# A reordered mixing stage, early fills of the routing table and a finer wait for the first expert tile

## Chip and metric

The kernel runs on one core of a Trainium2 chip. The metric is the device time of one execution in microseconds (us).

## The reference

It is one layer over 64 sequences of 32 rows of 256 channels (2048 rows, "tokens") in three parts, each behind a layer norm and each added to `x`:

```
x = x + cross_attention(layernorm(x), ctx_1024)      # 16 heads of 16, 257 context rows
x = x + rwkv(layernorm(x))
x = x + experts(layernorm(x))

def rwkv(x):
    h = rmsnorm(x) * ln1_w ; sh = shift(h)            # shift: the row before, 0 for the first
    k, v, r = mix_k(h, sh) @ W_key, mix_v(h, sh) @ W_value, sigmoid(mix_r(h, sh) @ W_recept)
    # over the 32 rows:  out = (a + e^(u+k) v) / (b + e^(u+k)),  a = ew a + e^k v,  b = ew b + e^k
    x = x + (r * out) @ W_out                         # time mix
    h = rmsnorm(x) * ln2_w ; sh = shift(h)
    return x + sigmoid(mix_r2(h, sh) @ W_recept2) * (relu(mix_k2(h, sh) @ W_key2)**2 @ W_value2)   # channel mix

def experts(x):                                       # 8 experts of 256 -> 1024 -> 256
    gate = softmax(x @ w_gate.T) ; take the best 2
    return sum over the 2 of gate * (gelu(x @ W1[e] + b1[e]) @ W2[e] + b2[e])
```

## The kernel before

**Numbers.** Most products run in three 16-bit passes: an operand is split into a high part (ScalarE copies it to f16) and a low part (POOL or VectorE subtracts the high part). So each operand costs a copy and a subtraction before TensorE may use it, and each product is three (`PASSES`, `product`).

**Stages.** Every engine has its program written out by hand; semaphores join them, and an engine runs its program strictly in order. The attention loops over 16 tiles of 128 rows (`attention_tiles`), 8 units each; in a unit ScalarE waits for TensorE's transposes ahead of `pt_high` (L1438). Then comes the mixing stage (`rwkv_pool`, `rwkv_scalar`, `rwkv_vector`, `rwkv_tensor`), then the experts (`moe_*`).

**The mixing stage** works on four chunks of 512 rows in six steps: step `s` runs the time mix of chunk `s` (`tm`), the channel mix of chunk `s-1` (`cm`), the routing of chunk `s-2` (`rt`) and prepares chunk `s+1` (`nx`). In a step TensorE runs, in this order: the attention's output projection of the next chunk (`wo`), the transposes for routing, the gate product of the channel mix (`r2`, into PSUM banks 6 and 7), eight key products (`key`), with the choice of experts (`choose`, 24 small 16-bit products) after the sixth, the transposes of the next chunk (`first_rows`), the values (`rows_out(5, ...)`, 96 products), the output product of the time mix, four of six projections (`kvr`), the transposes of the second norm, the last two projections, and the counts (`takers`).

Around it: for each of the eight keys ScalarE runs ReLU, square and high part (L468, L472, L476) and POOL the low part; both go round three buffers. VectorE runs the four mixes of the channel mix (L671) in one buffer of two halves, so the second pair waits for POOL's split of the first; then the recurrence (`wkv`) for each half of the channels: two scans, a reciprocal and the ratio; between the halves `front`, the residual and statistics of the next chunk. POOL computes the reciprocal roots by a power (L308, L404, L408). Small POOL subtractions share line L298 (`minus`).

**Routing.** Each row's two places are counted (`gates`, `places`) and the row is scattered by POOL with indirect DMAs, eight per chunk (L345), into `routed`, a table in device memory with a region of 2304 rows per expert. Steps 3 and 4 scatter chunks 0 and 1 (`scatter(s-3, ...)`); the last two chunks are scattered at the end. Expert tiles take 256 rows, so a region's last tile reaches past the rows in use: SyncE writes 256 rows of zeros there, one DMA for each expert, once the counts are known (L922). Only then, and when all scatters have landed, does it load the first two tiles. POOL splits the expert weights, from expert 7 down to 0 (`split_w1`, `split_w2`, L319 to L321), the first pair in the last steps of the mixing stage. TensorE's expert program for tile `j` starts with the transposes of tile `j+1`. There are 23 tiles.

SyncE also fills the table of results with 5888 KB once, after its last context load (L1196).

## Time and profile before

| | us |
|---|---|
| median of 3 runs | 1185.0 (1183.71 to 1185.56) |
| the profiled execution | 1184.5 |
| its span, first to last instruction | 1182.7 |
| TensorE products busy | 951.8 (80%) |
| VectorE busy | 711.4 (60%) |
| ScalarE busy | 556.1 (47%) |
| POOL busy | 718.4 (61%) |

PE is TensorE's product side, PEld its weight loads, DVE VectorE, ACT ScalarE, SP SyncE. The granted clock is in shares of 2.4 GHz. A share over the whole span averages stages with different limits; the stages are read one by one.

### The profile page before, as it was taken

The page shows a single profiled execution, that of the slowest core. Times are in us where ns is not written, and L with a number is a line of the kernel's source. Part 1 is how long each engine was busy: PE and PEld are TensorE (multiplying, and loading weights), DVE is VectorE, ACT ScalarE, POOL GpSimd, SP SyncE. Part 2 cuts the span into 40 slices and gives each one's busy share as a digit, 9 for nine tenths or more (in the row PEclk, how much of TensorE's full clock was granted, in tenths as well). Part 3 has the DMA queues.
Part 4 walks back from the last instruction along what each step waited for, and adds up shares of the span by engine and source line. Part 5 has one row for each costly group of instructions (what it writes and reads, how often), then busy time and mean ns, then how long its engine had stood idle before and what let it go on. Part 6 is the DMA issues. An engine that isn't in the chain of part 4 may idle for free.

```text
span 1182.7 us, 27576 instructions
## 1 busy us (share of the span) xinstructions
PE 951.8 (80%) x9101; PEld 718.7 (61%) x9102; DVE 711.4 (60%) x1444; ACT 556.1 (47%) x1186; POOL 718.4 (61%) x1025
## 2 busy tenths in 40 slices
PE   4656999999999999985587969656417999999994
PEld 3334677777777777763244636343305888888883
DVE  5423677777777777763849396862373663633343
ACT  0322566666666666652246463615104545454541
POOL 8389766666666666670226261664869999700495
PEclk9887899999999999997797989877657999999997
DMA  8000011111111111520000000210244555321325
GB/s 287 0 19 19 28 40 40 36 45 36 37 43 36 37 43 36 171 61 1 0 1 0 1 1 1 72 36 1 72 151 145 171 154 143 109 67 44 107 75 165
DMA packets 61194, 74.79 MB, mean 63 GB/s; under 512 B 4192, under 2 KB 54496, under 8 KB 60896
## 3 DMA queue, kind: packets, MB, share of 16 engines
q1 hardware_dynamic: 53728, 49.07, 13.9%
q0 software_dynamic: 7424, 25.17, 6.6%
q8 instruction: 25, 0.41, 0.1%
q14 instruction: 17, 0.14, 0.0%
HBM read 53.78 MB, written 20.45 MB: 63 GB/s over the span
## 4 chain that ended last, share of the span: by engine, by line
PE 62%; POOL 14%; DVE 9%; issue 6%; ACT 6%; DMA 1%; SPq 1%; DVEq 0%; POOLq 0%; ACTq 0%
PE PS L729 11%; PE PS L1168 10%; PE PS L1184 9%; PE PS L1665 6%; PE PS L1636 6%; PE PS L1653 6%; PE PS L1626 5%; PE PS L1680 4%; POOL arena L298 3%; POOL routed L345 1%; PE PS L1684 1%; DVE arena L1553 1%; PE PS L1594 1%; ACT arena L1438 1%; PE PS L1616 1%
## 5 line engine op out<-in xcount | busy, mean ns | idle before, releaser
L729 PE MATMUL PS<-arena 128*128 128x256 f16 (+2 forms) x1248 | 205.9, 331 | 49.4 <-POOL arena L298 41.6
L729 PEld LDWEIGHTS PS<-arena 128*128 128x128 f16 x1248 | 124.7, 106 | 128.9 <-POOL arena L298 44.1
L1438 ACT ACTIVATE arena<-PS 128x640 f16<-128x640 f32 x128 | 90.1, 704 | 185.1 <-PE PS L1684 185.1
L1130 DVE TENSOR_TENSOR arena<-arena 128x1024 f16<-128x1024 f32 x46 | 95.0, 2077 | 105.2 <-ACT arena L1026 105.2
L1534 DVE SCALAR_TENSOR_TENSOR arena<-PS,arena 128x640 f16<-128x640 f32 x128 | 105.4, 823 | 75.8 <-ACT arena L1438 75.8
L298 POOL TENSOR_TENSOR arena<-arena 128x512 f16<-128x512 f32 (+1 forms) x64 | 78.9, 1247 | 93.7 <-ACT arena L548 31.5
L1168 PE MATMUL PS<-arena 128*128 x1104 | 124.6, 273 | 11.2 <-issue 10.5
L1184 PE MATMUL PS<-arena 128*128 128x256 f16 x1104 | 126.4, 275 | 1.3 <-DVE arena L1113 0.7
L1168 PEld LDWEIGHTS PS<-arena 128*128 128x128 f16 x1104 | 105.9, 98 | 29.9 <-issue 17.2
L1563 DVE TENSOR_REDUCE arena<-PS 128x2 f32<-128x514 f32 x128 | 88.5, 692 | 55.9 <-PE PS L1653 55.9
L1184 PEld LDWEIGHTS PS<-arena 128*128 x1104 | 107.1, 99 | 17.2 <-issue 3.3
L1636 PE MATMUL PS<-arena 128*128 128x256 f16 x768 | 107.8, 278 | 6.7 <-DVE arena L1521 6.7
L1626 PE MATMUL PS<-arena 128*128 128x257 f16 x768 | 109.6, 279 | 1.4 <-ACT arena L1417 1.4
L1665 PEld LDWEIGHTS PS<-arena 128*128 128x128 f16 x2304 | 78.5, 98 | 49.4 <-issue 46.4
L1458 ACT ACTIVATE arena<-PS,arena 128x257 f32<-128x257 f32 x256 | 107.0, 474 | 1.1 <-DVE arena L1563 1.0
L1653 PE MATMUL PS<-arena 64*128 64x257 f32 x512 | 91.7, 436 | 9.6 <-POOL arena L1328 9.1
L1665 PE MATMUL PS<-arena 128*128 128x65 f16 x2304 | 93.6, 195 | 5.3 <-DVE arena L1534 2.5
L1033 ACT ACTIVATE arena<-PS,arena 128x256 f32<-128x256 f32 x184 | 76.8, 472 | 43.0 <-PE PS L1184 41.4
L1340 POOL TENSOR_SCALAR arena<-arena 128x128 f16<-128x128 f32 x128 | 38.4, 300 | 91.2 <-DVE arena L1544 88.7
L978 POOL DMA_INDIRECT arena<-returned,arena x32 | 35.5, 1109 | 88.2 <-issue 88.0
L1636 PEld LDWEIGHTS PS<-arena 128*128 128x128 f16 x768 | 75.1, 99 | 21.7 <-DVE arena L1521 11.2
L1680 PE MATMUL PS<-arena 128*128 128x128 f32 x512 | 84.1, 288 | 0.0
(228 smaller groups left out, 1763.4 us busy)
## 6 DMA issues: line engine op xcount, KB each, us to landing
arena<-in_ctx_t SPq DMA_DIRECT2D x64, 257.0 KB, 2.8
arena<-in_w POOLq DMA_DIRECT2D x16, 1024.0 KB, 6.2
returned<-arena SPq DMA_DIRECT2D x1, 5888.0 KB, 24.1
arena<-routed SPq DMA_DIRECT2D x23, 256.0 KB, 2.8
returned<-arena SPq DMA_DIRECT2D x23, 256.0 KB, 2.2
arena<-in_b SPq DMA_DIRECT2D x23, 128.0 KB, 3.2
arena<-in_w_all SPq DMA_DIRECT2D x1, 2312.0 KB, 12.7
arena<-in_x SPq DMA_DIRECT2D x4, 512.0 KB, 7.6
```

What stands on the lines that cost most here:

```text
L298: return g.tensor_tensor(out, a, b, ALU.subtract)
L729: ins = te.matmul(out, lhs(a), rhs(b), start=n == 0, stop=n == last)
L1168: ins = te.matmul(PS[:, 5 + par, D * u:D * (u + 1)], hid16[:, par, f, a, P * u:P * (u + 1)], weights(e, b, W2_AT + (2 * f + b) * D, D), st ...
L1184: ins = te.matmul(PS[:, 1 + f // 2, RT * (f % 2):RT * (f % 2 + 1)], weights(e, a, (2 * k + a) * FF + P * f, P), x16[:, par, k, b], start=m ...
L1438: s.activation(PT[:, HI], PS[:, 6:8].rearrange("p a n -> p (a n)")[:, 0:5 * P], ACT.Copy, scale=P_SCALE).then_inc(pt_hi, 1)
L1458: ins = s.activation(Pr[:, j, h], PS[:, 2 * j + h, 0:SK], ACT.Exp, bias=nm[:, j, h:h + 1])
L1534: v.scalar_tensor_tensor(PT[:, LO], PS[:, 6:8].rearrange("p a n -> p (a n)")[:, 0:5 * P], P_SCALE, PT[:, HI], ALU.mult, ALU.subtract).then ...
L1626: ins = te.matmul(PS[:, 4, 0:SK], W16[:, k, a, WK + P * j:WK + P * (j + 1)], ctx16[:, par, k, b, 0:SK], start=m == 0, stop=m == 5)
L1636: ins = te.matmul(PS[:, 5, 0:D], ctx16[:, par, k, a, P * j:P * (j + 1)], W16[:, k, b, WV:WV + D], start=m == 0, stop=m == 5)
L1653: ins = te.matmul(PS[:, 2 * j + h, 0:SK], Qbd[heads, b // 2, j, b % 2], Kt[heads, b % 2, j, 0:SK], start=True, stop=True)
L1665: ins = te.matmul(PS[:, 2 * (1 - j), OUT0 + 65 * h:OUT0 + 65 * (h + 1)], lhs, rhs, start=m == 0, stop=m == len(terms) - 1)
L1680: te.transpose(PS[:, 6, P * (2 * h + k):P * (2 * h + k + 1)], Pr[:, j, h, P * k:P * (k + 1)], ident)
```

## The change

1. The mixing stage gets a new order on all four engines. TensorE puts the choice after the third key, the values of tile 0 ahead of the next chunk's transposes, those of tiles 1 and 2 behind them, and those of tile 3 behind the output product; two projections come before and four behind the transposes of the second norm. In step 0 two projections come ahead of the output product. In step 4 the values run beside the keys, by key, into four banks. `wkv` is cut in `wkv_below` (clamp, product, first scan) and `wkv_ratio`. The second pair of mixes goes to the buffer `top`. The time mix ends before the channel mix on VectorE (`time_end`, `channel_end`). The clamp of `eu` moves from VectorE to POOL. The choice is eight fp32 products on an unsplit `x3T`, with weights `wg` loaded by a new DMA.
2. ScalarE fills all of `routed`, 1152 rows of 1 KB per attention tile, from the identity matrix. The eight DMAs of zeros, what computes their places and waits for them go.
3. `routed_sent` becomes one semaphore per chunk. VectorE computes how many chunks the first tile needs, POOL counts the landed chunks, and SyncE loads tile 0 when these are there, tile 1 when all are.

The core of the diff (buffers, semaphores and the moved bodies of `wkv` and of the ends of the mixes left out):

```diff
@@ POOL @@
+            def scatter_tile(c, n, i):
+                if n == 0 and i == 0:
+                    if c == 0:
+                        pool.wait_ge(region_filled, 16 * NT)
+                    pool.wait_ge(rows_ready, c + 1)
+                g.indirect_dma_start(routed, bass.IndirectOffsetOnAxis(ap=rows_u[:, c % 2, n, i:i + 1], axis=0), xn3[:, c % 2, i], None
+                                     ).then_inc(routed_sent[c], 16)
...
+            def euv_of(a, o):
+                pool.wait_ge(kvr_out, a * 6 + 3 * o + 1)
+                own.link(g.tensor_scalar(eu[:, o], eu[:, o], EM20, E20, ALU.max, ALU.min))
+                pool.wait_ge(kvr_out, a * 6 + 3 * o + 2)
+                g.tensor_tensor(euv[:, o], eu[:, o], vS[:, o], ALU.mult).then_inc(rwf, 1)
...
                 if tm:
-                    euv_of(0)
-                if cm:
-                    k2_lo_of(range(3))
-                if tm:
-                    rw_lo_of(0)
-                if nx:
+                    euv_of(s, 1)
+                if s < NC:
                     if cm:
-                        k2_lo_of(range(3, 6))
-                    first_rs(s + 1)
+                        k2_lo_of(range(3))
+                    if tm:
+                        rw_lo_of(0)
+                    if nx:
+                        if cm:
+                            k2_lo_of(range(3, 6))
+                        first_rs(s + 1)
+                        if cm:
+                            k2_lo_of(range(6, FC))
+                    elif cm:
+                        k2_lo_of(range(3, FC))
+                    if s >= 3:
+                        scatter(s - 3, 0)
+                    if tm:
+                        rw_lo_of(1)
+                    if s >= 3:
+                        scatter(s - 3, 1)
+                    if tm:
+                        pool.wait_ge(y_var, s + 1)
+                        g.tensor_tensor(rs2, ve2, neghalf[:, 0:CT], ALU.pow).then_inc(y_rs, 1)
+                    if nx:
+                        euv_of(s + 1, 0)
+                    if tm:
+                        pool.wait_ge(h2_t, s + 1)
+                        difference(d2T, h2T).then_inc(d2_t, 1)
                     if cm:
-                        k2_lo_of(range(6, FC))
...
+                        third_rs()
+                elif s == NC:
                     pool.wait_ge(h2_n, NC)
                     split_w1(NE - 1)
...
+                    for f in range(FC):
+                        k2_lo_of([f])
+                        scatter_tile(1, f // CT, f % CT)
+                    third_rs()
+                    scatter(2, 0)
+                    scatter(2, 1)
+                else:
+                    for a in range(NC - 1):
+                        pool.wait_ge(routed_sent[a], 2 * CT * 16)
+                        pool.sem_inc(chunks_in, 1)
+                    scatter(NC - 1, 0)
+                    scatter(NC - 1, 1)
                     split_w2(NE - 1)
+                    pool.wait_ge(routed_sent[NC - 1], 2 * CT * 16)
+                    pool.sem_inc(chunks_in, 1)
@@ ScalarE @@
+                if tm and cm:
+                    value_out(s, 1)
+                    gate_out(s, 1)
                 if rt:
+                    third_norm()
...
                 if nx:
                     front_rows(s + 1)
                     front_high(s + 1)
+                if tm and s:
+                    first_norm(s)
                 if tm:
                     rw_high(1)
...
                 if nx:
-                    key_out(s + 1, 1)
-                    first_norm(s + 1)
+                    if s:
+                        key_out(s + 1, 0)
+                    value_out(s + 1, 0)
...
                 if nx:
-                    value_out(s + 1, 1)
-                    gate_out(s + 1, 1)
+                    gate_out(s + 1, 0)
+                    key_out(s + 1, 1)
@@ VectorE @@
                 c, r = s - 1, s - 2
+                if s == 1:
+                    wkv_below(s, 0)
                 if cm:
                     dve.wait_ge(d2_t, s)
+                    need(dve, mix2_lo, c * 4)
                     for m, col in ((0, MK2), (1, MR2)):
                         for k in range(KC):
-                            need(dve, mix2_lo, c * 4 + 2 * m + k - 1)
...
+                if s in (NC - 1, NC):
+                    places(s - 3)
                 if tm:
...
+                    if s != 1:
+                        wkv_below(s, 0)
+                    wkv_ratio(s, 0)
                 if nx:
                     front(s + 1)
                 if tm:
-                    wkv(s, 1)
-                if nx:
+                    wkv_below(s, 1)
+                    if s == 0:
+                        front_low(1)
+                    wkv_ratio(s, 1)
+                if nx and s:
                     front_low(s + 1)
...
                 if rt:
+                    gates_shift(r)
+                if s >= NC:
                     gates(r)
                     places(r)
+                if tm:
+                    time_end(s)
+                if cm:
+                    channel_end(s, c)
+                if rt and s < NC:
+                    gates(r)
@@ TensorE @@
                 if cm:
-                    for f in range(6):
+                    for f in range(3):
                         key(f)
                 if rt:
-                    choose()
-                if cm:
-                    for f in range(6, FC):
+                    choose(r)
+                if cm and s < NC:
+                    for f in range(3, FC):
                         key(f)
+                    value_rows([0])
                 if nx:
                     first_rows(s + 1)
...
+                if s == 0:
+                    kvr(1, 0)
+                    kvr(1, 1)
+                if cm and s < NC:
+                    value_rows([1, 2])
                 if tm:
                     pe.wait_ge(rw_lo, s * 2 + 2)
...
+                if cm and s < NC:
+                    value_rows([3])
+                if s == NC:
+                    for f in range(FC):
+                        if f + 3 < FC:
+                            key(f + 3)
+                        if f == FC - 1:
+                            takers(r)
+                        pe.wait_ge(k2_lo, c * 8 + f + 1)
+                        for i in range(CT):
+                            for a, b in PASSES:
+                                ins = te.matmul(PS[:, i, 0:D], k216[:, f, a, P * i:P * (i + 1)], WV2[:, f, b],
+                                                start=f == 0 and (a, b) == PASSES[0], stop=f == FC - 1 and (a, b) == PASSES[-1])
+                            if f == FC - 1 and i % 2:
+                                ins.then_inc(val_ps, 1)
                 if nx:
-                    for i in range(4):
+                    for i in (range(2) if s else range(2, 4)):
                         kvr(s + 1, i)
                 if tm:
                     pe.wait_ge(h2_n, s + 1)
...
                 if nx:
-                    for i in range(4, 6):
+                    for i in range(2 if s else 4, 6):
                         kvr(s + 1, i)
@@ SyncE, experts @@
-            for e in range(NE):
-                at_row = sp.value_load(pad_at[0:1, e:e + 1], min_val=e * REG, max_val=e * REG + TOK)
-                sp.dma_start(routed[bass.ds(at_row, RT)].rearrange("(u p) d -> p u d", p=P), zeros.unsqueeze(1).to_broadcast([P, 2, D])).then_inc(pad_sent, 16)
...
+            chunks = sp.value_load(need_first[0:1, 0:1], min_val=1, max_val=NC)
+            wait_apart(sp, chunks_in, chunks)
             load(0, 0, 0)
+            load_b2(0, 0)
+            for c in range(NC):
+                sp.wait_ge(routed_sent[c], 2 * CT * 16)
             load(1, 0, 1)
@@ ScalarE, attention @@
+                    if n == 5:
+                        s.dma_start(routed[bass.ds(t * FILL, FILL)].rearrange("(p n) d -> p (n d)", p=P).rearrange("p (n d) -> p n d", d=P),
+                                    ident.unsqueeze(1).to_broadcast([P, FILL * D // (P * P), P])).then_inc(region_filled, 16)
```

## Rows read from the trace of the kernel before

**Rows 1.** The page, granted TensorE clock in 40 slices, tenths of full speed.
```profile
PEclk9887899999999999997797989877657999999997
```

**Rows 2.** Busy us and instructions by stretch (from:to), clock, DMA share, GB/s.
```profile
611.70:677.10 65.40, 51.80 (x305) 32.55 (x304) 43.58 (x65) 31.82 (x60) 28.26 (x24) 0.87 0.00 1
...
799.60:863.80 64.20, 31.59 (x212) 21.13 (x210) 20.92 (x39) 20.84 (x40) 43.48 (x32) 0.69 0.10 35
```
Engines stand in the order PE, PEld, DVE, ACT, POOL.

**Rows 3.** Waits of the mixing stage: total us, times, longest.
```profile
PE PS L729 <- POOL arena L298: 41.6, 7, 8.8
```

**Rows 4.** TensorE in order of time, step 1: start, us, what, [idle before].
```profile
612.42 2.79 PE L729 MATMUL PS<-arena 128*128 128x256 f16 x24 [0.69 <-ACT arena L459]
619.64 15.55 PE L729 MATMUL PS<-arena 128*128 128x256 f16 x72 [4.43 <-POOL arena L298]
643.65 1.97 PE L746 MATMUL PS<-arena 128*128 128x128 f32 x8 [8.45 <-ACT arena L431]
...
671.57 5.50 PE L729 MATMUL PS<-arena 128*128 128x512 f16 x24
```

**Rows 5.** TensorE in order of time, the gate products of steps 2 to 4.
```profile
685.00 12.23 PE L729 MATMUL PS<-arena 128*128 128x256 f16 x60 [3.57 <-POOL arena L298]
...
750.19 10.18 PE L729 MATMUL PS<-arena 128*128 128x256 f16 x49 [6.99 <-POOL arena L298]
...
810.35 16.37 PE L729 MATMUL PS<-arena 128*128 128x256 f16 x96 [8.79 <-POOL arena L298]
```

**Rows 6.** Step 1 in order of time: ScalarE's key chain, end of the time mix.
```profile
626.17 0.60 ACT L468 ACTIVATE arena<-PS 128x512 f32<-128x512 f32 x1 [0.70 <-PE PS L729]
...
638.79 0.63 ACT L476 ACTIVATE arena<-arena 128x512 f16<-128x512 f32 x1
...
641.52 2.07 ACT L431 ACTIVATE arena<-arena 128x256 f32<-128x256 f32 x4 [2.10 <-POOL arena L309]
...
661.58 1.28 DVE L704 SCALAR_TENSOR_TENSOR arena<-PS,arena 128x512 f32<-128x512 f32 x2
...
665.18 1.93 POOL L408 TENSOR_TENSOR arena<-arena 128x4 f32<-128x4 f32 x1 [2.15 <-DVE arena L710]
```

**Rows 7.** Groups by line, mixing stage: busy us, mean ns | idle before.
```profile
L298 POOL TENSOR_TENSOR arena<-arena 128x512 f16<-128x512 f32 (+1 forms) x64 | 78.9, 1247 | 93.7 <-ACT arena L548 31.5 <-ACT arena L476 29.0 <-ACT arena L480 22.7
L345 POOL DMA_INDIRECT routed<-arena x32 | 31.7, 989 | 13.5 <-issue 8.7 <-DVE arena L641 4.8
...
L321 POOL TENSOR_TENSOR arena<-arena 128x2048 f16<-128x2048 f32 x3 | 13.3, 4430 | 0.3
...
L540 ACT ACTIVATE arena<-arena 128x256 f32<-128x256 f32 x16 | 6.8, 497 | 0.3 <-POOL arena L408 0.3
```

**Rows 8.** In order of time, from the last value to the first expert product.
```profile
844.32 0.69 DVE L690 SCALAR_TENSOR_TENSOR arena<-arena,PS 128x512 f32<-128x512 f32 x1 [4.47 <-PE PS L729]
...
868.30 0.80 PE L729 MATMUL PS<-arena 128*128 128x8 f16 x24 [2.50 <-DVE arena L678]
...
877.37 0.98 POOL L345 DMA_INDIRECT routed<-arena  x1 [1.66 <-DVE arena L641]
...
886.28 0.97 POOL L345 DMA_INDIRECT routed<-arena  x1 [0.30 <-issue]
889.03 1.90 POOL L319 TENSOR_SCALAR arena<-arena 128x2048 f32<-128x2048 f32 x1 [1.78 <-DMA routed<-arena]
...
896.99 3.38 PE L1184 MATMUL PS<-arena 128*128 128x256 f16 x15 [0.68 <-DVE arena L1113]
```

**Rows 9.** SyncE's fill, its landing (page), ten us under it, ScalarE's wait in attention.
```profile
486.38 0.66 SPq L1196 DMA_DIRECT2D returned<-arena  x1
...
returned<-arena SPq DMA_DIRECT2D x1, 5888.0 KB, 24.1
...
490.00:500.00 10.00, 9.48 (x122) 7.42 (x122) 8.05 (x24) 5.99 (x16) 6.80 (x16) 1.00 1.03 292
...
521.43 0.70 ACT L1438 ACTIVATE arena<-PS 128x640 f16<-128x640 f32 x1 [1.16 <-PE PS L1684]
```

348 lines of the change are left out of this document (172 added, 176 removed).

## The prediction

> **What bounds the kernel now.** I read the granted clock by slice first, then engine times by stretch, then the waits of the mixing stage, then TensorE's order of time inside one of its steps. The clock row shows two dense stages, attention and experts, with TensorE nearly always at full clock, and between them (slices 18 to 30) a stage with lower digits [rows 1]. In one of its middle steps TensorE is busy 51.8 of 65.4 us at a mean granted clock of 0.87, and in the last large step 31.6 of 64.2 us at 0.69 [rows 2]. The list of waits says for whom: seven waits of 41.6 us in all for POOL's low-part subtractions [rows 3]. Within step 1 the reader sees three holes: 0.69 us before the output projection of the next chunk, 4.43 us before the gate product (the first of the 72 products), and 8.45 us before the transposes [rows 4]. After a hole the work itself is slow: 8 transposes take 1.97 us. The change reorders neither the attention nor the experts, so its worth is read here, as the distance between successive gate products: they start at 619.64, 685.00, 750.19 and 810.35 us [rows 4, 5].
>
> **Term 1, step 0.** Two projections (5.5 us: 24 products of 512 columns in 5.50 [rows 4]) move ahead of the output product. The second half of the recurrence moves behind the low part of the next chunk's rows, which waits for ScalarE; the output product starts later by about as much. The mixes no longer share a buffer, so VectorE's wait for POOL between the two pairs goes (at least one low part, 1.25 [rows 7]). Saved: 2 us, bounds 0 and 4.
>
> **Term 2, two full steps (gate product to gate product, steps 1 to 2 and 2 to 3).** What TensorE must do in one: 168 products of 256 columns at 2.79/24 = 0.116 us (output projection, gate, values, output) are 19.5; 120 of 512 columns at 5.50/24 = 0.229 (keys, six projections) are 27.5; three groups of transposes, half of 1.97 each at full clock, are 3; the choice 1: 51 us, against 65.4 and 65.2 [rows 4, 5]. In the new order the work follows so, all durations from [rows 4, 6, 7]. Gate 2.8 and first key 1.4: 4.2. From its first ReLU ScalarE's chain of copies lasts from 626.17 to 638.79 + 0.63: 13.3. Its first normalization starts only at 641.52, since POOL was late with the statistics; now VectorE makes the mixes under four projections instead of two and reaches those statistics some 5 us earlier against the gate product, so I take it right behind: 2.07, transposes 1: 16.4. Values of two tiles 5.6, output product 2.8: 24.8. That product waits for a low part behind ScalarE's evacuation of the transposes (1.2), a normalization (2.1), a copy (0.6) and POOL (1.25): 21.5, just in time. Then values of the last tile 2.8, two projections 5.5, transposes 1: 9.3. They cover the chain that ends the time mix: 661.58 to 665.18 is 3.6, POOL's power 1.93, ScalarE four copies about 1.8, of which 6.7 lie behind the product's end. Then four projections 11, ScalarE's last evacuation 0.7, output projection 2.8, transposes 1: 15.4. These cover the mixes and their split, which held the gate product back. 4.2 + 24.8 + 9.3 + 15.4 = 53.7 for 65.3. Saved: 2 x 11.6 = 23.2, bounds 12 (only the 4.43 hole and slow products after it) and 29 (all idle time).
>
> **Term 3, step 3.** No next chunk, so nothing covers the end. POOL's last low part for the values comes 14.7 after the first ReLU; four scatters at 0.99 + 0.30 = 1.29 are 5.2 and stand, as now, ahead of the low part that the output product waits for (1.25): 21.1 [rows 7, 8]. Output product 2.8, chain 6.7, cold transposes 2: 32.6. Now the gate product of step 4 starts after a second group of transposes and a hole of 8.79 [rows 5], 10.8 after the first group; in the new order the third normalization (2.07, as its sister) and those transposes run behind the mixes and end last: 12. Sum 4.2 + 32.6 + 12 = 48.8 for 60.2. Saved: 11.4, bounds 5 and 16.
>
> **Term 4, step 4, gate product to the last value.** Before: 844.32 - 810.35 = 34.0 [rows 5, 8]. POOL will split the first expert weight between the mixes' low parts and the first low part of the values: two scalings at 1.9, a subtraction of 4.4 and the load's issue, about a scatter's 1: 9.2 [rows 7, 8]. It starts some 1.5 before the gate product and ends about 8 after, when ScalarE's first square is ready: hidden by the gate and key products; with that cover gone it costs up to 4. Behind each low part (1.25) now stands a scatter (1.29), which the next low part waits out: 2.6, slower than ScalarE's 1.5 a round. 8 + 7 x 2.6 + 1.25 = 27.5; the last 12 products 1.4 to 2.6: 29.5. The values, until now after the last key, run beside the keys. Saved: 4.5, bounds -2 and 9.
>
> **Term 5, last value to first expert product.** Before: 896.99 - 844.32 = 52.7 [rows 8], with a scatter group and weight splits on POOL ahead of the last eight scatters. Now: evacuation 0.7, addition about 1.2, statistics 3: 4.9; POOL's power 1.9 as its sister, normalization 2.1, transposes 2, copies 1.2, choice in fp32 1.3 (a shape the trace does not show: between the present 0.8 and 3). From the choice to the last chunk's first scatter it was 877.37 - 868.30 = 9.1, of which 0.8 the choice and 1.7 a wait for scatters: 6.6. Sum 20.0; chunk 2's scatters, 10.3, run under it, from the power on. Eight scatters 10.3: 30.3. From the end of the last scatter to the first expert product it was 896.99 - 887.25 = 9.7, of which 1.8 landing. SyncE's eight padding DMAs leave this way; at 0.66 an issue [rows 9] they are worth 0 to 5.3, I take 3.6, which leaves 6.1. Sum 36.4. Saved: 16.3, bounds 10 and 22.
>
> **The finer wait** for the first tile I cost at nothing. TensorE's program places the transposes of tile 1 ahead of the products of tile 0, and the load of tile 1 waits for all chunks. Were it not so, some 4 us would come forward and be lost again at tile 1. VectorE's extra operations for it (about 1 us) hide under the last scatters.
>
> **The fills.** ScalarE issues 16 DMAs of 1152 KB in attention. The nearest row is SyncE's fill of 5888 KB: its issue holds the queue 0.66 us, the transfer lasts 24.1. ScalarE waits 1.16 us for TensorE ahead of the instruction that the issue precedes, so I take 0; at 2 us an issue it is 16 x 0.84 = 13. While the 5888 KB moved, at 292 GB/s, TensorE was busy 9.48 of 10 us [rows 9].
>
> **The clamps** that move from VectorE to POOL (each at most a subtraction's 1.25) lie off the path: what they feed is awaited only behind VectorE's reciprocal.
>
> **Sum.** -2 - 23.2 - 11.4 - 4.5 - 16.3 = -57.4. The experts stay bound by TensorE and shift whole. POOL's later splits start some 10 us later against them than now; by the reference's inputs every expert has at least 297 rows, so two tiles, and the second expert's first products have two tiles of 96 products (22 us) ahead of them. The profiled execution took 1184.5, 1.8 of it outside its span of 1182.7; the runs' median is 1185.0. 1184.5 - 57.4 = 1127.1: I forecast 1127.
>
> **The rivals.**
> (a) The forecast, 0.66, its own range 1115 to 1137.
> (b) The new queues bite, 0.19: ScalarE's mixing copies stand behind evacuations that wait for projections, POOL's low parts behind a power and scatters. For it: POOL's subtractions already head the waits [rows 3]. Against: the working leaves them some 3 us to spare per step, and it decides from there. If each of four steps gives back 4 us: 1143.
> (c) TensorE filled to its 51 us per step, and the upper bounds after it, 0.11: 6 more in term 2, 5 and 5 in terms 3 and 5: 1111.
> (d) Attention pays, 0.04, the other side: at 5888/24.1 KB per us each 1152 KB takes 4.7 us, and a context load behind it comes so much later. Exposed whole, 16 x 4.7 = 75: 1202, slower; it passes the time before from 3.7 us exposed per fill. Against: the long fill did not slow TensorE [rows 9]. For: SyncE issues that fill behind its last context load, so none fell into the stretch. The Trainium skill, DMA: Bandwidth & Descriptors, section Issuing engines are not separate DMA queues, says that transfers started by ScalarE, SyncE or GpSimd run on the same 16 engines and interleave, so that another issuing engine gives no protection; this trace has the two kinds side by side nowhere.
>
> **How the numbers follow.** About 0.2% (2.4 us) is what a measurement can tell from no change. (a), (b) and (c) are faster: 0.96. A part of (d) may cancel the gain: same 0.01, slower 0.03. The likeliest is 1127. Cutting off the outer part of (c), a third of (b) and all of (d) leaves 1111 to 1144.
>
> **What would show it.** Gate products about 54 us apart twice, then 49; in steps 1 and 2 no hole over 3 us and a granted clock over 0.95; low parts 2.6 us apart in step 4; first expert product near 840 us, right behind the transposes of tile 1; later tiles as far apart as before; attention as long as before. I am wrong if the gate product of steps 2 and 3 still waits for a low part, if POOL holds the values of step 4 by more than its scatters, or if attention grows by over 3 us.

## The result and the profile after

The changed kernel takes 1153.34 us (median of 4 runs, 1151.85 to 1155.23) against 1184.4 (1183.71 to 1185.56) beside it: ratio 0.9738, 95% interval 0.9719 to 0.9756. It is faster by 31 us; forecast were 57, and 1153 lies above the range of 1111 to 1144. The profiled execution has a span of 1150.8 against 1182.7.

Where the 31.9 us of span lie is read from the same marks as in the prediction. The gate product of step 1 is not the start of a row after the change; ScalarE's first Tanh on it starts at 620.76, and in step 2 that Tanh (678.11) comes 1.51 after the gate product (676.60), so 619.25 is taken. The last value is the second of two VectorE operations from 818.21, some 818.9. The last column is the best kernel of the study (e12).

| from, to | before | forecast | after | e12 |
|---|---|---|---|---|
| start to gate product, step 1 | 619.64 | 617.6 | 619.25 | 619.1 |
| to gate product, step 2 | 65.4 | 53.7 | 57.4 | 52.6 |
| to gate product, step 3 | 65.2 | 53.7 | 60.8 | 53.2 |
| to gate product, step 4 | 60.2 | 48.8 | 53.1 | 53.7 |
| to the last value | 34.0 | 29.5 | 28.4 | 68.2 with the next |
| to the first expert product | 52.7 | 36.4 | 38.8 | |
| to the first output product of the experts | 13.7 | 13.7 | 20.9 | 14.8 |
| to the end | 272.0 | 272.0 | 272.2 | 272.4 |

Missing are 1.6 us in term 1, 10.8 in term 2, 4.3 in term 3 and 2.4 in term 5, and 7.2 are lost in the experts' first tiles, which the forecast shifted whole; term 4 came out 1.1 better.

The page's granted clock (it answers to [rows 1]), and busy time by stretch of the changed kernel (it answers to [rows 2]):

```profile
PEclk9877899999999999997879898897858999999997
...
619.25:676.60 57.35, 50.81 (x314) 31.91 (x312) 43.26 (x64) 31.69 (x60) 34.07 (x26) 0.94 0.00 1
676.60:737.40 60.80, 50.79 (x314) 32.39 (x312) 48.05 (x82) 33.04 (x64) 37.11 (x29) 0.92 0.10 35
737.40:790.49 53.09, 36.02 (x233) 25.39 (x232) 39.84 (x65) 25.68 (x50) 33.65 (x29) 0.79 0.06 21
...
857.71:878.57 20.86, 14.49 (x101) 11.36 (x101) 20.41 (x22) 8.58 (x16) 19.56 (x10) 0.76 0.35 117
```

Step 1 of the changed kernel in order of time, first TensorE (it answers to [rows 4]), then POOL, with the last of VectorE's statistics of the next chunk (DVE) and ScalarE's normalization of it (ACT):

```profile
614.95 17.44 PE L789 MATMUL PS<-arena 128*128 128x256 f16 x96 [4.31 <-ACT arena L483]
...
635.85 0.50 PE L888 MATMUL PS<-arena 128*128 128x256 f16 x3 [1.57 <-POOL arena L301]
...
639.99 0.82 PE L888 MATMUL PS<-arena 128*128 128x256 f16 x3 [2.54 <-POOL arena L301]
641.55 0.82 PE L888 MATMUL PS<-arena 128*128 128x256 f16 x3 [0.74 <-POOL arena L301]
642.16 1.91 PE L806 MATMUL PS<-arena 128*128 128x128 f32 x8
...
650.11 2.78 PE L789 MATMUL PS<-arena 128*128 128x256 f16 x24
...
625.85 1.16 POOL L301 TENSOR_TENSOR arena<-arena 128x512 f16<-128x512 f32 x1 [4.61 <-ACT arena L500]
...
627.02 0.15 DVE L632 TENSOR_SCALAR arena<-arena 128x4 f32<-128x4 f32 x1
...
628.89 8.00 POOL L301 TENSOR_TENSOR arena<-arena 128x512 f16<-128x512 f32 x5 [0.37 <-ACT arena L500]
636.86 1.66 POOL L311 TENSOR_TENSOR arena<-arena 128x8 f32<-128x8 f32 x1
...
638.78 2.71 POOL L301 TENSOR_TENSOR arena<-arena 128x512 f16<-128x512 f32 x2
638.86 2.08 ACT L455 ACTIVATE arena<-arena 128x256 f32<-128x256 f32 x4 [0.68 <-POOL arena L312]
```

The reader is to see one queue. From 625.85 to 641.49 POOL is at work with under 1 us of idle time: low parts of 1.16 while VectorE does other things, then five in 8.00 (1.6 each), a power, two more. VectorE has the statistics of the next chunk ready at 627.17, but the power that needs them starts at 636.86, behind the five low parts, and the normalization behind the power at 638.86. TensorE takes tile 0's values key by key behind it (L888), with holes, and the transposes (L806) stand behind them at half speed (1.91; 1.04 at 660.69, later in the step). The list of waits for steps 1 and 2 names the same pair, and the page's group of small POOL subtractions has a mean of 1353 ns where [rows 7] had 1247:

```profile
PE PS L888 <- POOL arena L301: 11.0, 10, 3.0
```

The start of step 3 (TensorE's gate product answers to [rows 5]), with POOL's and VectorE's instructions ahead of it:

```profile
726.10 0.97 POOL L315 DMA_DIRECT2D arena<-in_w  x1
727.09 0.95 POOL L318 DMA_DIRECT2D arena<-in_w  x1
...
727.34 4.66 DVE L748 SCALAR_TENSOR_TENSOR arena<-arena 128x512 f32<-128x512 f32 x1
...
728.05 3.39 POOL L301 TENSOR_TENSOR arena<-arena 128x512 f16<-128x512 f32 x3
...
735.64 1.97 PE L806 MATMUL PS<-arena 128*128 128x128 f32 x8 [4.85 <-ACT arena L516]
737.40 8.66 PE L789 MATMUL PS<-arena 128*128 128x256 f16 x42
```

The last mix takes VectorE 4.66 us (the others 0.74) and ends at 732.0, just after three low parts of POOL in a row. The third normalization stands behind it on ScalarE.

From the end of the mixing stage into the experts (it answers to [rows 8]):

```profile
829.60 3.58 PE L838 MATMUL PS<-arena 128*128 128x8 f32 x16 [1.18 <-ACT arena L536]
...
848.80 0.96 POOL L347 DMA_INDIRECT routed<-arena  x1 [0.30 <-issue]
...
853.77 4.06 POOL L324 TENSOR_TENSOR arena<-arena 128x2048 f16<-128x2048 f32 x1
853.99 3.98 DVE L1195 TENSOR_TENSOR arena<-arena 128x128 f32<-128x128 f32 x1
855.91 1.11 PE L1255 MATMUL PS<-arena 128*128 128x128 f32 x4 [4.30 <-DMA arena<-routed]
857.71 6.97 PE L1287 MATMUL PS<-arena 128*128 128x256 f16 x48 [0.69 <-issue]
863.25 4.08 POOL L324 TENSOR_TENSOR arena<-arena 128x2048 f16<-128x2048 f32 x1
863.29 4.19 DVE L1214 TENSOR_TENSOR arena<-arena 128x128 f32<-128x128 f32 x1
...
871.14 7.08 PE L1287 MATMUL PS<-arena 128*128 128x256 f16 x48 [6.02 <-DVE arena L1186]
878.57 5.43 PE L1271 MATMUL PS<-arena 128*128 x48 [0.34 <-DVE arena L1234]
```

VectorE computes the way back of the rows (the table, 853.0 to 870.3) only after the low part of tile 0, beside POOL's weight splits. Two small operations of 128x128 take 3.98 and 4.19 us, each ending with the split's subtraction beside it; 0.29 is their time elsewhere (e5). The low part of tile 1 stands behind the table, and TensorE waits 6.02 us.

### The profile page after: what moved, and what is told of

It reads as the page before. It is cut to its first block, busy times and chain, and to the rows that moved or that the text cites. A ratio compares the mean times of both kernels' runs of the same rounds, so it can differ in the third digit from the quotient of the medians.

```text
span 1150.8 us, 27531 instructions
## 1 busy us (share of the span) xinstructions
PE 955.2 (83%) x9069; PEld 719.8 (63%) x9070; DVE 720.9 (63%) x1433; ACT 555.4 (48%) x1186; POOL 739.0 (64%) x1032
## 3 DMA queue, kind: packets, MB, share of 16 engines
q1 hardware_dynamic: 51824, 46.98, 13.3%
## 4 chain that ended last, share of the span: by engine, by line
PE 59%; POOL 15%; DVE 13%; issue 6%; ACT 5%; DMA 1%; POOLq 0%; DVEq 0%; SPq 0%; ACTq 0%
PE PS L1271 8%; PE PS L789 8%; PE PS L1287 7%; PE PS L1746 6%; PE PS L1775 6%; PE PS L1763 6%; PE PS L1736 5%; PE PS L1790 4%; POOL arena L1073 3%; POOL arena L301 2%; PE PS L888 2%; PE PS L806 1%; PE PS L1794 1%; DVE arena L1663 1%; DVE arena L748 1%
## 5 line engine op out<-in xcount | busy, mean ns | idle before, releaser
L789 PE MATMUL PS<-arena 128*128 128x512 f16 (+1 forms) x768 | 154.0, 363 | 12.4 <-ACT arena L483 5.7
L1234 DVE TENSOR_TENSOR arena<-arena 128x1024 f16<-128x1024 f32 x46 | 97.5, 2133 | 98.0 <-ACT arena L1121 98.0
L789 PEld LDWEIGHTS PS<-arena 128*128 128x128 f16 x768 | 79.4, 105 | 80.7 <-issue 7.7
L301 POOL TENSOR_TENSOR arena<-arena 128x512 f16<-128x512 f32 (+1 forms) x64 | 85.5, 1353 | 60.8 <-ACT arena L504 29.1
L1271 PEld LDWEIGHTS PS<-arena 128*128 128x128 f16 x1104 | 105.8, 98 | 29.7 <-issue 16.9
L1673 DVE TENSOR_REDUCE arena<-PS 128x2 f32<-128x514 f32 x128 | 88.6, 692 | 56.2 <-PE PS L1763 56.2
L1775 PEld LDWEIGHTS PS<-arena 128*128 128x128 f16 x2304 | 78.1, 98 | 49.3 <-issue 46.2
L1073 POOL DMA_INDIRECT arena<-returned,arena x32 | 35.5, 1111 | 84.0 <-issue 84.0
L1746 PEld LDWEIGHTS PS<-arena 128*128 128x128 f16 x768 | 74.7, 99 | 21.6 <-DVE arena L1631 11.3
## 6 DMA issues: line engine op xcount, KB each, us to landing
returned<-arena SPq DMA_DIRECT2D x1, 5888.0 KB, 27.3
```

Of the source, the lines that this page charges most:

```text
L301: return g.tensor_tensor(out, a, b, ALU.subtract)
L789: ins = te.matmul(out, lhs(a), rhs(b), start=n == 0, stop=n == last)
L1234: v.tensor_tensor(hid16[:, par, f, LO], gel[:, f], hid16[:, par, f, HI], ALU.subtract).then_inc(g_lo, 1)
L1271: ins = te.matmul(PS[:, 5 + par, D * u:D * (u + 1)], hid16[:, par, f, a, P * u:P * (u + 1)], weights(e, b, W2_AT + (2 * f + b) * D, D), st ...
L1746: ins = te.matmul(PS[:, 5, 0:D], ctx16[:, par, k, a, P * j:P * (j + 1)], W16[:, k, b, WV:WV + D], start=m == 0, stop=m == 5)
L1775: ins = te.matmul(PS[:, 2 * (1 - j), OUT0 + 65 * h:OUT0 + 65 * (h + 1)], lhs, rhs, start=m == 0, stop=m == len(terms) - 1)
```

## The experiments

Times are medians of 5 runs (e7: 11); each ratio is to the kernel before, run beside it, with its 95% interval. The changed kernel's is 0.9738 (0.9719 to 0.9756).

**e1, the table ahead of the first tile.**

```diff
@@ VectorE, experts @@
-            x_lo(0, 0)
             flat = lambda t: t.rearrange("p t e -> p (t e)")
...
+            x_lo(0, 0)
             expert_tiles(dve, step)
```

> Against the changed kernel (1153.3 us) VectorE's work for the way back of the rows (order, weights, early counts) goes ahead of the low part of the first expert tile again, as it stood before the change; nothing else is edited. Theory A: in the changed kernel this work starts only when the first tile has come (853.0), then meets POOL's weight split and lasts until 870.3, so the low part of tile 1 is late and TensorE waits 6.02 us. Moved ahead it runs in VectorE's idle time from 845.8 to 852.4 and beside scatters instead of a split: the wait of 6.02 goes, first expert product to first output product falls from 20.9 to about 14, total about 1146.5. Rival B: the start of the experts is held by the contention of VectorE's low parts of the hidden layer with POOL's split, whatever the table does; then the wait moves to the first output product and the total stays above 1151.

1154.42 us, 0.9751 (0.9738 to 0.9764): no gain. In order of time, the table's end, POOL's split and TensorE:

```profile
850.76 2.52 DVE L1209 TENSOR_SCALAR arena<-arena 128x10 int32<-128x10 f32 x1
...
855.39 4.12 DVE L1213 SCALAR_TENSOR_TENSOR arena<-arena 128x128 f32<-128x128 f32 x1
...
851.34 1.91 POOL L322 TENSOR_SCALAR arena<-arena 128x2048 f32<-128x2048 f32 x1
...
855.30 4.06 POOL L324 TENSOR_TENSOR arena<-arena 128x2048 f16<-128x2048 f32 x1
...
863.40 8.26 PE L1286 MATMUL PS<-arena 128*128 128x256 f16 x48 [4.57 <-DVE arena L1186]
...
879.97 6.84 PE L1270 MATMUL PS<-arena 128*128 x48 [2.63 <-DVE arena L1232]
```

The table starts 5.8 us earlier (847.2), but its tail still meets the split: the VectorE operation of 850.76 ends at 853.28 where POOL's ends at 853.25, that of 855.39 at 859.51 where POOL's ends at 859.36. The wait moved from tile 1 to tile 0. Neither theory as it stood: the place of the table was not enough, and it was not the hidden layer either.

**e5, and the split behind the table.**

```diff
@@ POOL @@
                     scatter(NC - 1, 1)
+                    pool.wait_ge(back_ready, 1)
                     split_w2(NE - 1)
```

> The kernel of e1 (the table for the way back ahead of the first expert tile) with one wait more: POOL starts the split of the second weights of expert 7 only when that table is done. In e1 the table stretched: from 850.8 on one small VectorE operation ended with each of POOL's long operations (2.52, 1.98, 4.12 and 2.44 us instead of 0.2 to 0.3), so the wait of TensorE had only moved from tile 1 to tile 0. Theory A: VectorE's operations with two operands in its memory and POOL's exclude each other, and the split locks the table out. With the split behind it the last four end within 2 us, the split starts about 2 us later than in e1, first expert product to first output product falls from 20.9 (changed kernel) to 14 to 16, total about 1147 to 1149. Rival B: the hidden layer's low parts on VectorE meet the next splits anyway; the output product stays 20 us behind the first product, total 1152 or more.

1147.22 us, 0.9696 (0.9682 to 0.9711). Table and first output product:

```profile
849.43 0.17 DVE L1210 TENSOR_SCALAR arena<-arena 128x10 int32<-128x10 f32 x1
...
850.03 0.29 DVE L1214 SCALAR_TENSOR_TENSOR arena<-arena 128x128 f32<-128x128 f32 x1
...
872.96 5.43 PE L1271 MATMUL PS<-arena 128*128 x48 [0.50 <-DVE arena L1233]
```

The same two operations take 0.17 and 0.29; first expert product to first output product is 14.5 (858.47 to 872.96). Theory A. The 7 us of the experts are the split and the table holding each other up, as against e1 nothing changed but the one wait.

**e6, the finer wait used.** TensorE's transposes of tile 1 stand behind the products of tile 0.

```diff
-                if not last_tile(j):
+                first = isinstance(j, int) and j == 0
+                if not last_tile(j) and not first:
                     transposes(j + 1, i + par, 1 - par)
...
                     ins.then_inc(hid_ps, 1)
+                if first:
+                    transposes(1, 0, 1)
```

> The kernel of e5, and TensorE runs the hidden products of tile 0 ahead of the transposes of tile 1 (the only edit more). The prediction gave the finer wait no worth because those transposes stand ahead of the products and tile 1 waits for all chunks: tile 0 is there some 5.4 us before tile 1 (850.5 and 855.9 in the changed kernel). Theory A (that sentence is right): now the first expert product starts some 4 us earlier, right behind the low part of tile 0, and most of it stays, as tile 1 has landed by the time tile 0's products end: total 2 to 4 us below e5. Rival B: it is lost again at tile 1 (evacuation, low part, transposes behind the products): total within 1 us of e5.

1147.31 us, 0.9696 (0.9682 to 0.9709), as e5. The first expert product starts 5.1 us earlier than in e5, the first output product at the same time (872.96 there):

```profile
853.36 7.57 PE L1288 MATMUL PS<-arena 128*128 128x256 f16 x48 [1.61 <-DVE arena L1187]
...
864.72 7.02 PE L1288 MATMUL PS<-arena 128*128 128x256 f16 x48 [2.92 <-ACT arena L1129]
873.03 5.43 PE L1271 MATMUL PS<-arena 128*128 x48 [1.29 <-DVE arena L1233]
```

Rival B: lost again at tile 1, as the prediction had said and theory A had not.

**e7, the fills alone.** The kernel before with change 2's sixteen DMAs of ScalarE and POOL's wait for them.

> The kernel before with the sixteen fills of 1152 KB from ScalarE added in attention and nothing else of the change (the zeroed tails stay too). Theory A: they are hidden, as the prediction has it: total within 2 us of the kernel before (1183.8 to 1184.4), first output projection behind attention at 536.7 as before. Rival B: they cost attention something that the changed kernel gains elsewhere: up to 13 us by the bound of the prediction for the issues, up to 75 by that for the transfers, so 1186 or more.

1183.73 us against 1183.06, 1.0002 (0.9993 to 1.0012). Theory A: the fills cost the kernel nothing.

**e2, without the second half of the recurrence.** In `wkv_below` and `wkv_ratio` the operations named below are skipped where `s and o`.

> The changed kernel without six two-input VectorE operations of the recurrence for the second half of the channels in chunks 1 to 3 (one product, both scans, the sum below the line, and two of the three operations on the ratio; the reciprocal and the last product stay). This part of the result is left out. It is these that run beside ScalarE's key chain and POOL's low parts. Theory A: POOL's chain of low parts paces the values of tile 0, and it is lengthened by VectorE's two-input operations, which POOL's subtractions wait out (1.6 us each in the chain, 1.15 alone). Without them the low parts take 1.15 to 1.25, tile 0's values end about 21.7 us after the start of the gate product instead of 24.8, and three steps gain about 3 us each: total about 1144. Rival B: ScalarE's three operations per key set the pace (1.5 us per key); then the low parts get shorter but come as late, and the total stays within 2 us of 1153.

1146.28 us, 0.9686 (0.9672 to 0.9699), 7 us below the changed kernel. POOL's low parts fall to 1.24 (from 1.6 in step 1 and 6.47/4 in step 2):

```profile
685.68 4.95 POOL L301 TENSOR_TENSOR arena<-arena 128x512 f16<-128x512 f32 x4 [1.61 <-ACT arena L500]
```

From output product to output product steps 1 to 2 take 55.5 (changed kernel 58.2) and 2 to 3 57.0 (58.0). Theory A, two thirds of its size: VectorE's work beside POOL's low parts is one cause of the long chain, not the only one. The omission also takes VectorE's own time away, so what it shows is an upper bound for the waiting alone.

**e3, the third normalization between the pairs of copies.** `third_norm()` moves into the loop of the copies, ahead of `m == 1`.

> The changed kernel with one move on ScalarE: the third normalization stands after the copies of the first pair of mixes instead of after both pairs and the last two evacuations. Theory A: at the start of steps 3 and 4 TensorE's transposes for routing wait 4.85 and 5.81 us for this normalization alone, which was ready to run from 726.1 and 783.2; then the last low part of the mixes bounds the gate product: step 3 starts some 3 us and step 4 some 1 us earlier, total about 1149. Rival B: the mixes bound the gate product there anyway; the hole moves behind the transposes and the total stays within 1 us of 1153.

1151.86 us, 0.9731 (0.9718 to 0.9745). From the counts to the gate product step 3's start takes 4.8 us (changed kernel 7.0) and step 4's 6.9 (8.0); but in step 4 the stretch to the last value block is 28.2 instead of 26.7, as POOL's weight split, behind the low parts of the mixes, comes later against the keys. Theory A at both places, and part of it given back in step 4; what remains, 1.5 us, is no more than the intervals leave open.

**e4, the weight loads later.** `load_w1(NE - 1)` and `load_w2(NE - 1)` stand behind `euv_of(s, 1)`.

> The changed kernel with POOL's issue of the two first expert-weight loads in step 3 moved from ahead of the mixes' low parts to behind them. Theory A: those two issues (0.97 and 0.95 us at 726.1) put three low parts back to back into the time of the last mix, which VectorE then needs 4.66 us for instead of 0.74; without them the last mix ends near 729 instead of 732.0, the gate product of step 3 starts 2 to 3 us earlier, total about 1151. Rival B: the mix is held by the low parts wherever they stand, as each takes 1.15 of POOL's time; then the last mix ends within 1 us of 732 and the total does not move.

1149.69 us, 0.9711 (0.9698 to 0.9725). The four mixes of step 3 take 3.64 instead of 6.65, from the counts to the gate product 3.7 instead of 7.0:

```profile
723.72 3.64 DVE L747 SCALAR_TENSOR_TENSOR arena<-arena 128x512 f32<-128x512 f32 x4
```

Theory A, and a little more than it gave.

**e8, the chain relieved in another way.** Two low parts on VectorE, the power behind the third low part, ScalarE's normalization inside its key chain, the transposes ahead of tile 0's values; in step 3 the output product's low part ahead of the scatters.

> The changed kernel with POOL's chain between the first key and the values relieved in steps 1 to 3: the low parts of keys 6 and 7 go to VectorE, behind its reciprocal; the power for the next chunk stands behind the third low part, that for the time mix's first half behind the sixth; ScalarE normalizes the next chunk inside its key chain; TensorE's transposes of that chunk stand ahead of the values of tile 0. In step 3 the low part for the output product stands ahead of the scatters. Theory A: POOL's chain (eight low parts, one more and a power) holds tile 0's values until 24.8 us after the gate product's start in step 1 and 24.1 in step 2; of this about 2 us are exclusion by VectorE (e2), the rest the chain itself. Relieved, tile 0's values end 4 us earlier in steps 1 and 2 and 2 us earlier in step 3: total about 1143. Rival B: ScalarE's 1.5 us per key is the next bound, or VectorE is then late with the recurrence: tile 0's values end at most 1 us earlier, total 1150 or more.

1150.06 us, 0.9717 (0.9704 to 0.973). In step 1 nothing came of it, from the chunk's output projection to the output product 35.1 as before (35.2):

```profile
637.11 1.97 PE L807 MATMUL PS<-arena 128*128 128x128 f32 x8 [4.93 <-ACT arena L448]
638.87 10.13 PE L889 MATMUL PS<-arena 128*128 128x256 f16 x72
```

The wait moved to ScalarE's normalization, a single hole of 4.93, and the 72 products behind it, which began at a granted clock of 0.50, took 10.13 us (72 x 0.116 = 8.4 at full). Neither theory: the output product comes 2.1 and 3.0 us earlier against the gate product in steps 2 and 3, and the total gains a third of what A gave.

**e9, power last.** All eight low parts in a row, values of three tiles in a row. ScalarE's part of the edit, the high part for the output product ahead of the copies of the transposes, is left out here.

```diff
@@ POOL @@
-                    if tm:
-                        rw_lo_of(0)
-                    if nx:
-                        if cm:
-                            k2_lo_of(range(3, 6))
-                        first_rs(s + 1)
-                        if cm:
-                            k2_lo_of(range(6, FC))
-                    elif cm:
-                        k2_lo_of(range(3, FC))
+                        k2_lo_of(range(3, FC))
+                    rw_lo_of(0)
+                    if nx:
+                        first_rs(s + 1)
@@ TensorE @@
-                    value_rows([0])
+                    value_rows([0, 1, 2])
                 if nx:
                     first_rows(s + 1)
...
-                    value_rows([1, 2])
```

> The changed kernel with another order in steps 1 and 2: POOL runs all eight low parts in a row, and the low part of the time mix's first half and the power for the next chunk's normalization behind them; TensorE runs the values of tiles 0, 1 and 2 in a row and the next chunk's transposes behind them; ScalarE makes the high part for the output product ahead of the copies of these transposes (in step 3 only the one low part moves). Theory A: the power (1.7 to 2.1 us) and that low part (1.2 to 1.6) stand inside the chain that holds tile 0's values; out of it, tile 0's values end some 3 us earlier, and the output product starts 2 to 3.5 us earlier in each of steps 1 and 2, about 1 in step 3: total 1145 to 1149. Rival B: what holds the values is ScalarE's key chain and the exclusion by VectorE, so the low parts come as late as now: output product at most 1 us earlier per step, total 1151 or more.

1149.08 us, 0.97 (0.9681 to 0.9718). Output product to output product, steps 1 to 2: 55.0 (58.2); steps 2 to 3 60.1 (58.0): the hole ahead of step 3's gate product stays, and the 51 value products behind the last low part of step 3 took 8.33 us instead of 6.86. Against the gate product the output product comes 2.9 us earlier in step 1 and 3.2 in step 2: theory A there, but 1.5 later in step 3.

**e10, scatters early.** Six of step 3's scatters ahead of its first low part, two behind the last.

> The changed kernel with the eight scatters of chunk 0 in step 3 placed elsewhere on POOL: six into its idle time ahead of the first key's low part (8.6 us idle there), two behind the low part for the output product. Theory A: in step 3 four scatters stand ahead of that low part and four ahead of the power for the second norm; the step's term 3 came out 4.3 us short through these and the low parts of the keys. Moved, the output product starts 1 to 3 us earlier and the gate product of step 4 as much: total 1150 to 1152. Rival B: the first low part is now late by the scatters that overrun the idle time, or the step is held by VectorE's chain behind the output product: total within 1 us of 1153.3.

1153.06 us, 0.9744 (0.973 to 0.9757). Rival B: the last low part of the keys comes 22.2 us after the gate product with and without the move, and the power for the second norm then waits 9.62 us for VectorE, so the scatters had held neither.

**e11, together, and e12, without the scatters' move.**

> Everything together on the changed kernel: the table ahead of the first tile and the split behind it (e5), power and low part behind the eight low parts (e9), scatters early in step 3 (e10), the loads of the first expert weights behind these scatters (as in e4, later still), the third normalization between the two pairs of copies in step 3 alone (from e3). Theory A: these waits lie at different places and add: -6 from the experts' start, -3 to -4 from the start of step 3, -3 to -7 from the chain of low parts, -1 to -3 from step 3: 1135 to 1141. Rival B: they share one bound (ScalarE's key chain behind the gate product, POOL's total work per step) and less than half of the last three remains: 1143 or more.

> The kernel of e11 with the scatters of step 3 back where the changed kernel has them, and the two weight loads behind the mixes' low parts as in e4 (in e11 TensorE waits 2.03 and 0.39 us for ScalarE among the keys of step 3, which waits for low parts that stand behind the moved scatters). Theory A: the move of the scatters is worth nothing or costs up to 1 us, as e10 alone showed no gain: total 1138 to 1140.5. Rival B: together with the other moves it was worth something: total 1141.5 or more.

e11: 1139.8 us, 0.963 (0.9616 to 0.9644). e12: 1137.74 us, 0.9617 (0.9604 to 0.963), the best whole kernel. The waits add: alone, e5, e9, e4 and e3 gained 6.1, 4.3, 3.7 and 1.5 us, 15.6 in all, and e12 gains 15.6. The scatters' move was worth nothing; e12 also puts the weight loads elsewhere than e11 does, so what each of the two gave is not separated. Steps 1 to 3 of e12:

```profile
619.10:671.74 52.64, 48.41 (x314) 30.27 (x312) 41.56 (x63) 31.24 (x60) 32.66 (x26) 1.00 0.00 1
671.74:724.92 53.18, 47.88 (x315) 30.11 (x313) 43.77 (x78) 32.77 (x64) 33.70 (x26) 1.00 0.00 1
724.92:778.59 53.67, 35.65 (x235) 25.06 (x233) 43.33 (x70) 25.98 (x50) 39.98 (x32) 0.78 0.17 60
```

Two steps take the 53.7 of the prediction, at full clock. Step 3 does not take its 48.8.

**e13 and e14, what holds step 3.** e13: `choose(r)` behind the eight keys in steps 2 and 3. e14: e12 with e2's omission.

> The kernel of e12 with the choice of experts in steps 2 and 3 behind the last key instead of behind the third, and ScalarE's copy of its scores behind the key chain. In e12 step 3 is still 53.7 us long against 48.8 in the prediction: its last low part ends 22.4 us after the gate product's start (prediction 18.9). Theory A: the choice, sixteen products in 1.85 us, stands among the keys, ScalarE waits 1.14 us for the fourth key behind it and POOL 1.24 and 1.61 for ScalarE, so the chain of low parts is that much longer; behind the keys the choice runs in TensorE's holes, and steps 2 and 3 lose 1 to 2 us each: total 1134 to 1136.5. Rival B: POOL's low parts beside VectorE's recurrence (1.5 us each) set the end of that chain, and the choice only fills a wait: total within 1 us of e12 (1137.7).

> The kernel of e12 without the six two-input operations of VectorE that e2 leaves out (this part of the result is left out). Theory A: in e12 steps 1 and 2 TensorE is nearly full (52.6 and 53.2 us), so little is left to gain there (0 to 1 us each), but in step 3, where TensorE has no next chunk to work on, low parts of 1.15 instead of 1.5 end the chain some 2 us earlier: step 3 falls to 51 to 52, total 1134 to 1136.5. Rival B: step 3 is held by ScalarE's key chain and the choice: step 3 stays above 53, total within 1 us of e12.

e13: 1138.91 us, 0.9619 (0.9603 to 0.9635): the total is rival B's, but as two steps that cancel. Step 2 takes 51.8 us (53.2), as theory A had it, and step 3 takes 56.2 (53.7), where ScalarE now waits 2.58 us for VectorE (the first half of the recurrence) instead of 1.14 for the fourth key. e14: 1133.76 us, 0.9576 (0.9562 to 0.9589): theory A in sign, but step 3 is 52.7, and its last low part still comes 21.7 us after the gate product. So VectorE's work beside the low parts is under 1 us of the 4 to 5 missing there. What holds the rest is not shown: ScalarE's key chain, with the choice and the recurrence's copy in it, is a candidate, and no run separated these.

## Why the prediction was wrong

**Right: direction, bound, place.** Mixing was the stage that paid; attention did not (e7); later tiles are as far apart as before; the finer wait is worth nothing, for the reason given (e6). Term 4 was 28.4 for 29.5, in part by luck: the sum has POOL pace the keys at 2.6 us a round, but POOL's low parts come 2.34 apart (798.53, then 800.98, 803.32 and 805.67), and it is TensorE that takes 2.6 for a key and its values, without a hole.

**Term 1** (-2 forecast, -0.4 measured). In this execution attention's end already lay 2.2 us earlier (first output projection at 534.42 against 536.65). That much comes without an edit: e11, with the same attention as the changed kernel, has 537.19. Step 0 itself got 1.8 longer: two evacuations now stand behind the copies of the mixes on ScalarE, and the projection of chunk 2 waits 4.31 us for them.

**Term 2 is the step that failed** (-23.2 forecast, -12.4 measured). What failed is the time from the first ReLU to the end of the transposes, 16.4 us: ScalarE's chain of 13.3, its first normalization "right behind", the transposes. POOL's queue is in that sum nowhere, though between the first key and tile 0's values it has nine low parts and a power, and runs them in order. The reason given was that POOL's power is late because VectorE's statistics are. The trace of before has them ready over 3 us ahead of the power, which follows a low part without a pause:

```profile
633.99 1.14 DVE L596 TENSOR_SCALAR arena<-arena 128x4 f32<-128x4 f32 x1
...
638.45 2.58 POOL L308 TENSOR_TENSOR arena<-arena 128x8 f32<-128x8 f32 x1
```

In the changed kernel the statistics do come earlier, and the power starts 9.7 us behind them. So the transposes are done 24.8 us after the gate product in step 1 and 25.8 in step 2, where the prediction had 20.6. In step 1 the 4.2 us are 1.4 of ScalarE's chain (it waits for POOL among the last keys), 0.7 of its wait for the power, 1.2 of tile 0's values behind the last low part, and 0.9 of transposes at the lower clock. Behind them step 1 went as forecast (32.5 for 33.1), and the low part that the output product needs was there in time, as the sum had it.

The length of POOL's chain has two measured parts: VectorE's recurrence beside it (e2: the output product 2.3 and 2.7 us earlier in steps 1 and 2) and the power and one more low part inside it (e9, 2.9 and 3.2). A third part lies at the end of step 2: two DMA issues of POOL, not costed since they were not moved, push three low parts onto a mix (e4, 3.7 us from the counts to the gate product instead of 7.0). The three overlap, as their sum is more than the 10.8 missing. A step as short as the 53.7 can be had: e12 has 52.6 and 53.2, though for steps 2 to 3 the sum counts an output projection (2.8 us) that step 2 does not have, as there are only four chunks.

Rival (b) named POOL's low parts behind a power, and put the margin at 3 us per step; the margin was not there, and even its 1143 lies 10 us below the measured time.

**Term 3** (-11.4, -7.1): the last low part comes 22.2 us after the gate product instead of 18.9. Of this 1.9 is the later first ReLU: behind the 4.85 hole the gate product began at a granted clock of 0.50. The other 1.4 are the chain behind that ReLU, 16.1 for the 14.7 of the sum; before the change step 3 had 16.7 there. The scatters were not it (e10). What else holds it stayed partly open (e13, e14).

**Term 5** (-16.3, -13.9) fell short at two places. The choice took 3.58 us where 1.3 was taken out of 0.8 to 3; it runs at a granted clock of 0.50 behind a hole, and takes 1.85 at full clock. The upper bound had been worked out too low as well. What stands ahead of the choice came 1.4 us shorter than its sum. From the end of the last scatter (849.76) to the first expert product (857.71) it is 7.9 us instead of 6.1: of the 3.6 taken for the eight padding DMAs, 1.8 came. No run took this term apart.

**The experts "shift whole"**: they lost 7.2 us. The prediction counted VectorE's extra operations (1 us, under the last scatters) but not that the low part of tile 0 moves ahead of the whole table, nor that POOL's split now follows the last scatter at once (849.79), where it had waited 1.78 us for the scatters to land [rows 8]. So the table meets a weight split (e1, e5).

**The mechanism behind three of these** is told by rows: a VectorE operation that meets POOL's ends with it, 0.03 us behind in one row of e1 and 0.15 in the next, and POOL's low parts take 1.5 to 1.6 us beside the recurrence where one takes 1.15 alone. The Trainium skill, SBUF — State Buffer, section Who interferes with whom, states this as an exclusive lock: a VectorE instruction with two inputs in SBUF, or a single-input one in a two-port mode, and a GpSimd instruction that reads SBUF wait for each other in full, while one with at most one such input outside those modes goes on. The trace agrees: in e5 the low part of tile 0, with one operand in PSUM, takes 0.69 beside a split, and two of that form take 1.29 in step 1 of the changed kernel (645.23) while POOL is idle. By that rule the prediction could have priced both sides: the subtraction of 1247 ns mean in [rows 7] already held such waits. That the single-input operation of e1 (850.76) was in a two-port mode is not shown.

**The fills** (rival d): sixteen of 1152 KB side by side with the context loads came at no price, ratio 1.0002 (e7). They do slow other transfers. On the changed kernel's page (issues, KB each, median us to landing):

```profile
routed<-arena ACTq DMA_DIRECT2D x16, 1152.0 KB, 6.1
returned<-arena SPq DMA_DIRECT2D x1, 5888.0 KB, 27.3
```

SyncE's fill had taken 24.1 us [rows 9]; the fill that ScalarE issues at 490.2, under it, lands after 13.2; and the slowest context load of the attention's loop takes 5.6 us instead of 3.0. The rule that the prediction cited beside that rival (the Trainium skill, DMA: Bandwidth & Descriptors, section Issuing engines are not separate DMA queues) says that the two interleave, and these rows agree. Nothing waited long enough for any of them to show in the time.

## What to carry to other kernels

When an order of work is changed, write out each engine's queue of the new order as a whole, with its sum between the first input and the last output, and not only the chain through one item; POOL's nine low parts and a power took 15.6 us in step 1, where the sum had only the 13.3 of the ScalarE chain that feeds them. Lay every POOL operation beside what VectorE does in the same microseconds, since a moved VectorE block is paid where it lands (here 7 us, won back by moving it again and adding one wait). Moves that repair different waits add up (1153.3 to 1137.7), while a relief that only shortens one queue can hand the wait to the next one, with a hole and a lower clock (e8, step 1).

## What the runs showed of the hardware

- VectorE operations of 0.17 to 0.29 us took up to 4.19 beside POOL operations of 1.9 to 4.1, each ending with POOL's; adding a wait for POOL made the kernel 7 us faster (e1 to e5).
- The fp32 choice (eight products in the program, 16 of 8 columns in the trace) takes 1.85 us at full clock and 3.58 at a granted clock of 0.50, where the 24 products in 16-bit took 0.80 [rows 8], also at 0.50.
- After a hole of 4.85 us eight transposes took 1.97, at a granted clock of 0.50, and the next 42 products 8.66; in e12, after a hole of 1.65, they took 1.06 and 6.67, at 1.00.
- Beside ScalarE's fills SyncE's transfer of 5888 KB takes 27.3 us for 24.1, and the kernel no longer (e7: 27.3, ratio 1.0002).
